# An audio tower layer with eight experts: ScalarE's tables in two blocks, the router inside the last expert branch, wider VectorE instructions

## The edit

The scores run one slot earlier (z is `t.at(3)`, one more slot in all, six `xa` buffers in place of three), and the exp of the following tile e (`t.at(2)`) stands between the second and the third unit of iteration one on ScalarE. Softplus stands before the experts' Gelus of iteration two. Each block reloads the Gelu table: four loads per slot, where there were three. On TensorE, both high products of iteration one come before both low ones; in iteration two the last branch is split, and the transposes of xf, the router, the shared units and the logits lie inside it. The refinement's high products come before the transposes of x1, and its weights are multiplied by the integration weight once, on GpSimd. VectorE's combinations work on pairs of 256 columns.

```diff
-            for t in range(-2, NT + 3):
+            for t in range(-3, NT + 3):
...
+            pool.wait_ge(stage_in[2], 16)
+            r2m = staged("r2").rearrange("p (c m) -> p c m", c=REF // P)
+            TT(r2m, r2m, pv("iw").unsqueeze(1).to_broadcast([P, REF // P, D]), ALU.mult).then_inc(set_pool, 1)
...
# TensorE, iteration one
-                    expert_control(ctl[1], 0, t, hm1_v, en1_v, hl1_g, eb1_sb, u1_ps, 2 * D)
+                    expert_hi(ctl[1], 0, t, hm1_v, 0, 2 * D)
...
-                    expert_control(ctl[0], 1, t, hm1_v, en1_v, hl1_g, eb1_sb, u1_ps, 2 * D)
+                    expert_hi(ctl[0], 1, t, hm1_v, 0, 2 * D)
+                    expert_end(ctl[1], 0, t, en1_v, 2 * D)
+                    expert_lo(ctl[1], 0, t, hl1_g, eb1_sb, u1_ps, 2 * D)
+                    expert_end(ctl[0], 1, t, en1_v, 2 * D)
+                    expert_lo(ctl[0], 1, t, hl1_g, eb1_sb, u1_ps, 2 * D)
+
+                if o.exists():
+                    passed(pe, rgh_sb, o)
+                    passed(pe, y_v, o, back=1)
+                    for w in range(2):
+                        for c in range(REF // P):
+                            mm(refined, rgp[0][:, c, :], r2[w][:, c, :], start=(w == 0 and c == 0), stop=False)
...
# TensorE, iteration two
+                if n.exists():
+                    passed(pe, hm2_v, n, per=3)
+                    passed(pe, u2_sb, n, per=BR, step=1)
+                    expert_hi(ctl[1], 1, n, hm2_v, 0, 512)
+
                 if f.exists():
                     passed(pe, xf_v, f)
                     for q in range(KD):
...
                 if n.exists():
-                    passed(pe, hm2_v, n, per=3)
-                    passed(pe, u2_sb, n, per=BR, step=1)
-                    expert_control(ctl[1], 1, n, hm2_v, en2_v, hl2_g, eb2_sb, u2_ps, 3 * D)
+                    expert_hi(ctl[1], 1, n, hm2_v, 512, 3 * D)
+                    expert_end(ctl[1], 1, n, en2_v, 3 * D)
 
                 if f.exists():
                     passed(pe, xfT_sb, f)
                     passed(pe, mv2_v, f)
                     hidden(pd, HID, w1r, range(1), xfT, KD, rh_ps)
...
+                    hidden(pb, P, w1s, range(1), xfT, KD, s1_ps)
...
+                    hidden(pa, P, w1e, range(1), xfT, KD)
+
+                    passed(pe, rh_sb, f)
+                    mm(pd[:, 0:E], rh[:, :], pv("w2r", HID), start=True, stop=True).then_inc(lg_ps, 1)
+
+                if n.exists():
+                    expert_lo(ctl[1], 1, n, hl2_g, eb2_sb, u2_ps, 3 * D)
...
# ScalarE
-                AF(sa[0:HID, :], pb[0:HID, 0:P], ACT.Gelu, bias=pv("b1s", HID))
-                AF(sb[0:HID, :], pb[0:HID, 0:P], ACT.Gelu, bias=pv("b1s", HID)).then_inc(s_sb, 1)
+                AF(sab[0:HID, :, :], pb[0:HID, 0:P].unsqueeze(1).to_broadcast([HID, 2, P]), ACT.Gelu,
+                   bias=pv("b1s", HID)).then_inc(s_sb, 1)
...
                     unit(t, 1, u1_sb, u1_ps, ctl[1], 2)
+                nc.scalar.preload_act_table_set("exp_and_others")
+                if e.exists():
+                    passed(act, smax_v, e)
+                    passed(act, eT_ps, e, back=1)
+                    AF(ex[:, :], sc[:, :], ACT.Exp, scale=-1.0, bias=nmx[:, e.s:e.s + 1],
+                       accum_out=esum[:, e.s:e.s + 1]).then_inc(ex_sb, 1)
+                nc.scalar.preload_act_table_set("gelu_and_others")
                 if t.exists():
                     unit(t, 2, u1_sb, u1_ps, ctl[0], 2)
...
-                    shared_units(n, s2_ps, s2_sb, sh2, sa2, sb2, halt2_ps, sl2_v)
+                    shared_units(n, s2_ps, s2_sb, sh2, sab2, halt2_ps, sl2_v)
+
+                nc.scalar.preload_act_table_set("softplus")
+                if m.exists():
+                    passed(act, u2_sb, m, per=BR)
+                    AF(rb[m.s][:, :, :], rb[m.s][:, :, :], ACT.Softplus).then_inc(sp2_sb, 1)
+                if t.exists():
+                    passed(act, u1_sb, t, per=BR)
+                    passed(act, x1_v, t, back=1)
+                    AF(pq[:, :, 0, :], rb[t.s][:, :, :], ACT.Softplus).then_inc(sp1_sb, 1)
+
+                nc.scalar.preload_act_table_set("gelu_and_others")
+                # then the experts' Gelus of n; the three loads that stood behind them are gone
...
# VectorE
-                    part_lo(t, gh1_sb, gl1_v, last_g, back)
-                    end_lo(t, 0, gl1_v, hm1_v, en1_v)
-                    mask_hi(t, 1, e1_sb, hm1_v, last_ps, back)
-                    end_lo(t, 1, gl1_v, hm1_v, en1_v)
+                    mask_hi(t, 1, e1_sb, hm1_v, last_ps, back)
+                    part_lo(t, gh1_sb, gl1_v, last_g, back)
+                    for j in range(2):
+                        end_lo(t, j, gl1_v, hm1_v, en1_v)
...
-                    link(V.tensor_scalar(t1[:, :], u0[n.s][:, :], nh[:, :], None, ALU.mult))
-                    V.tensor_tensor(v1[n.s][:, :], acc[:, 0, :], t1[:, :], ALU.mult)
-                    link(V.tensor_tensor(t2[:, :], acc[:, 1, :], t1[:, :], ALU.mult))
+                    link(V.scalar_tensor_tensor(vu[n.s][:, :, :], acc[:, :, :], nh[:, :],
+                                                u0[n.s][:, :].unsqueeze(1).to_broadcast([P, 2, D]), ALU.mult, ALU.mult))
...
-                link(V.tensor_tensor(yt[:, :], refined, pv("iw"), ALU.mult))
...
-                    link(V.tensor_tensor(t1[:, :], tan[m.s][:, 0, 0, :], tan[m.s][:, 0, 1, :], ALU.add))
+                    passed(dve, sp2_sb, m)
+                    link(V.tensor_tensor(tan[m.s][:, 1, :, :], rb[m.s][:, :, :], gw[:, :, :], ALU.mult))
+                    link(V.tensor_tensor(both[:, :, :], tan[m.s][:, 0:2, 0, :], tan[m.s][:, 0:2, 1, :], ALU.add))
                     # the expert masks of iteration two follow here
...
-                    link(V.tensor_tensor(t1[:, :], t1[:, :], tan[m.s][:, 0, 2, :], ALU.add))
-                    link(V.scalar_tensor_tensor(t1[:, :], t1[:, :], 0.5, v1[m.s][:, :], ALU.mult, ALU.mult))
+                    link(V.tensor_tensor(both[:, :, :], both[:, :, :], tan[m.s][:, 0:2, 2, :], ALU.add))
...
-                    passed(dve, sp2_sb, m)
-                    link(V.tensor_tensor(sp2[:, :, :], rb[m.s][:, :, :], gw[:, :, :], ALU.mult))
+                    passed(dve, u1_g, m)
+                    link(V.tensor_tensor(both[:, :, :], both[:, :, :], vu[m.s][:, :, :], ALU.mult))
...
-                    link(V.tensor_tensor(t2[:, :], sp2[:, 0, :], sp2[:, 1, :], ALU.add))
-                    link(V.tensor_tensor(t2[:, :], t2[:, :], sp2[:, 2, :], ALU.add))
-                    passed(dve, u1_g, m)
-                    link(V.tensor_tensor(t2[:, :], t2[:, :], u1[:, :], ALU.mult))
-                    link(V.tensor_tensor(t1[:, :], t1[:, :], t2[:, :], ALU.subtract))
+                    link(V.scalar_tensor_tensor(t1[:, :], both[:, 0, :], 0.5, both[:, 1, :], ALU.mult, ALU.subtract))
```

More of the change, by code:

```diff
@@ L34 @@
 BR = 3
+NX = 2 * NS
 LN_EPS = 1e-5
@@ L76, in __init__ @@
         self.low = self.n if low is None else low
+        self.x, self.turn = self.n % NX, self.n // NX
     def at(self, k):
@@ L147, in audio_layer @@
         small = sb("small", [P, 8])
-        half, hb2h, dcol, swc, omsw, ebuf = (small[:, i:i + 1] for i in range(6))
+        half, hb2h, dcol, swc, omsw, homsw, nomsw = (small[:, i:i + 1] for i in range(7))
         eps_t = sb("eps_t", [P, 1])
@@ L169, in audio_layer @@
         assert NSTAGED + 3 * 3 * D <= NWORK
-        xa = [sb(f"xa{s}", [P, D]) for s in range(NS)]
+        xa = [sb(f"xa{s}", [P, D]) for s in range(NX)]
         xT = sb("xT", [P, KD, P])
         sc = sb("sc", [P, P])
-        smx = sb("smx", [P, NS])
         nmx = sb("nmx", [P, NS])
@@ L223, in audio_layer @@
         h2c = sb("h2c", [P, 1])
-        v1 = [sb(f"v1{s}", [P, D]) for s in range(NS)]
+        vu = [sb(f"vu{s}", [P, 2, D]) for s in range(NS)]
         x1 = [sb(f"x1{s}", [P, D]) for s in range(NS)]
         x1T = sb("x1T", [P, 2 * KD, P])
-        u1 = sb("u1", [P, D])
         t1 = sb("t1", [P, D])
-        t2 = sb("t2", [P, D])
+        both = sb("both", [P, 2, D])
         x2 = sb("x2", [P, D])
@@ L247, in audio_layer @@
         stage_in = [sem(f"stage_in{i}") for i in range(len(_STAGED))]
-        x_in = [sem(f"x_in{s}") for s in range(NS)]
+        x_in = [sem(f"x_in{s}") for s in range(NX)]
         y_out = [sem(f"y_out{s}") for s in range(NS)]
@@ L423, in shared_control, with spans @@
                 last.then_inc(done, 1)
-            def expert_control(dst, j, tile, hi_v, end_v, lo_g, end_sb, done, ncols):
-                spans = [(a, min(ncols, a + 512)) for a in range(0, ncols, 512)]
-                rows = MR if j == 0 else P
[L429 to L437, removed]
+            def spans(ncols):
+                return [(a, min(ncols, a + 512)) for a in range(0, ncols, 512)]
@@ new lines, in expert_hi, with expert_end @@
+            def expert_hi(dst, j, tile, hi_v, a, z):
+                for c in range(PC):
+                    if j == 0 and a == 0 and c == 2:
```

(46 more changed lines are left out.)

93 lines of the change are left out of this document (47 added, 46 removed).

## What the kernel has to compute

```python
attn = softmax(x @ x.T / sqrt(D)) @ x                    # per segment, 128 rows
h = attn; xn = layernorm(h); h = h + xn + gate * retrieved(xn)
xf = layernorm(h)
top2 = top_k(softmax(gelu(xf @ router_w1 + b) @ router_w2 + b), 2)
v = 0; integrated = xf
for _ in range(2):
    ctx = concatenate([integrated, v])
    shared_ctrl = gelu(ctx @ shared_w1 + b) @ shared_w2 + b
    ctrl[j] = gelu(ctx @ expert_w1[e_j] + b) @ expert_w2[e_j] + b     # j = 0, 1
    # each of the three branches:  a, b, g = split(ctrl, 3)
    #   v_n = sigmoid(a) * v - softplus(b) * (x - mu);  x_n = x + 0.1 * sigmoid(g) * v_n
    x_next, v_next = weighted sum of the three branches
    halt = sigmoid(gelu(integrated @ halt_w1 + b) @ halt_w2 + b)
    integrated += halt * (x_next - integrated);  v += halt * (v_next - v)
refined = gelu(integrated @ refine_w1 + b) @ refine_w2 + b
out = h + xf + integration_weight * refined
```

## Where the time went without the edit

| what | value |
|---|---|
| time, median of 3 runs | 964.01 us (958.92 to 969.05) |
| the profiled execution's own time | 960.8 us |
| its span | 959.0 us |
| mean granted TensorE clock | 0.932 |
| TensorE matmuls busy | 802.6 us (84%) |
| VectorE busy | 693.3 us (72%) |
| ScalarE busy | 554.3 us (58%) |
| GpSimd busy | 302.6 us (32%) |
| chain that ended last, by engine | VectorE 46%, TensorE 27%, issue 15%, ScalarE 7%, GpSimd 5% |

### Its profile

The page is one execution under the profiler, slowest core; times in us unless marked ns, Lnnn a source line. Parts: engine busy times, 40 slices in busy tenths (PEclk is TensorE's granted clock), DMA queues, the critical chain, the costliest instruction groups (busy, mean ns, idle before and its releaser), DMA issues.

```text
span 959.0 us, 14857 instructions
## 1 busy us (share of the span) xinstructions
PE 802.6 (84%) x4784; PEld 665.7 (69%) x4784; DVE 693.3 (72%) x1708; ACT 554.3 (58%) x1392; POOL 302.6 (32%) x393
## 2 busy tenths in 40 slices
PE   4578888888888898888888888888888988988875
PEld 2457677776777687777777777767776776776764
DVE  3846778768678678687787686687787787786743
ACT  7355475465565655654754655656656556556555
POOL 1523234225133233333343242242332332333111
PEclk7569999999999999999999999999999999999896
DMA  8000000000000000000000000000000000000000
GB/s 323 0 6 6 6 1 12 1 12 12 1 12 12 1 12 12 1 12 11 2 12 10 3 12 1 12 12 1 12 12 1 11 8 0 7 7 0 6 7 12
DMA packets 7709, 14.40 MB, mean 15 GB/s; under 512 B 792, under 2 KB 6864, under 8 KB 7248
## 3 DMA queue, kind: packets, MB, share of 16 engines
q1 hardware_dynamic: 7632, 13.45, 3.9%
HBM read 10.30 MB, written 3.15 MB: 14 GB/s over the span
## 4 chain that ended last, share of the span: by engine, by line
DVE 46%; PE 27%; issue 15%; ACT 7%; POOL 5%; DMA 0%; POOLq 0%; DVEq 0%; ACTq 0%
PE ctl L434 7%; DVE hm_hi L928 6%; DVE work L967 6%; DVE work L1003 3%; PE ctl L443 3%; DVE gl L942 3%; PE pa L412 3%; DVE work L965 2%; DVE xf L1061 2%; ACT mexp L743 2%; POOL rs L376 2%; DVE work L1030 2%; DVE holo L1025 2%; PE pb L412 2%; ACT gh L720 2%
## 5 line engine op out<-in xcount | busy, mean ns | idle before, releaser
L335 POOL TENSOR_TENSOR hm_lo<-gl,mexp 128x256 fp32r<-128x256 f32 x144 | 121.5, 863 | 388.2 <-DVE gl L942 388.2
L434 PE MATMUL ctl<-w2e_hi,hm_hi 128*128 128x512 f32 (+1 forms) x432 | 170.1, 401 | 3.1 <-DVE hm_hi L928 1.7
L434 PE MATMUL ctl<-w2e_lo,hm_hi 128*128 128x512 f32 (+1 forms) x432 | 159.2, 380 | 0.0
L928 DVE TENSOR_TENSOR hm_hi<-ge,mexp 128x256 fp32r<-128x256 f32 x144 | 89.6, 632 | 48.6 <-ACT mexp L743 38.6
L443 PE MATMUL ctl<-w2e_hi,hm_lo 128*128 128x512 f32 (+1 forms) x432 | 112.7, 380 | 3.0
L434 PEld LDWEIGHTS ctl<-w2e_hi,hm_hi 128*128 128x128 f32 x432 | 87.8, 203 | 26.2 <-DVE hm_hi L928 14.9
L443 PEld LDWEIGHTS ctl<-w2e_hi,hm_lo 128*128 128x128 f32 x432 | 77.9, 202 | 33.7 <-POOL hm_lo L335 20.4
L713 ACT ACTIVATE ge<-pa,par 128x128 f32<-128x128 f32 x192 | 53.7, 355 | 81.8 <-PE pa L412 81.8
L434 PEld LDWEIGHTS ctl<-w2e_lo,hm_hi 128*128 128x128 f32 x432 | 88.6, 205 | 11.4
L731 ACT ACTIVATE work<-ctl 128x256 f32<-128x256 f32 (+1 forms) x144 | 68.9, 479 | 38.8 <-PE ctl L446 38.8
L412 PE MATMUL pa<-x1T,par 128*128 128x128 f32 x768 | 89.7, 275 | 0.0
(11 more groups left out here) (175 smaller groups left out, 1838.2 us busy)
## 6 DMA issues: line engine op xcount, KB each, us to landing
out_dram<-y SPq DMA_DIRECT2D x24, 128.0 KB, 1.7
work<-params_dram SPq DMA_DIRECT2D x1, 2560.0 KB, 10.4
xa<-x_dram SPq DMA_DIRECT2D x16, 128.0 KB, 2.3
work<-params_dram SPq DMA_DIRECT2D x1, 1664.0 KB, 13.9
par<-params_dram SPq DMA_DIRECT2D x1, 1280.0 KB, 16.5
xa<-x_dram SPq DMA_DIRECT2D x8, 119.0 KB
par<-params_dram SPq DMA_DIRECT2D x1, 530.5 KB, 4.6
work<-params_dram SPq DMA_DIRECT2D x1, 512.0 KB, 3.6
```

The costliest lines, as they stand in the source:

```text
L335: TT(hm[1][:, j, c, :], gl[:, c, :], pairs(tile, j, c), ALU.mult).then_inc(done, 1)
L434: mm(dst[:, a:z], hm[0][:, j, c, :], w2e[i][:, c, a:z], start=(c == 0 and i == 0), stop=False)
L928: V.tensor_tensor(hm[0][:, j, c, :], ge[:, c, :], pairs(tile, j, c), ALU.mult).then_inc(done, 1)
```

## Measured

The edit saved 5.1% of the run time.

The changed kernel takes 914.99 us (median of 4 runs, 911.22 to 915.68); the kernel before, run beside it, 963.42 us (958.92 to 969.05). The ratio is 0.9487, 95% interval 0.943 to 0.9543: 5% faster, 48 us.

What follows compares the result with a forecast made beforehand. Bound: a VectorE-TensorE-ScalarE ring, about 36 us per tile, worst at the router. Net 2.3 to 2.8 us over 24 tiles gives 55 to 67 us, less about 3 us and some TensorE waits; 56 us taken: 908 us, range 880 to 938.

Steps and rivals of the forecast that it cites:

- a ring through VectorE, TensorE and ScalarE: Steady state: no single engine full; the time is set by this chain closing once per tile, about 36 us.
- its worst stop at the router: At the router VectorE waits 4.1 us per tile for the logits and TensorE stands 2.0 us for xf.
- The logits forecast some 3.5 us earlier: 512 branch columns ahead of xf's transposes, softplus and exp no longer before xfT's copy: logits some 3.5 us earlier.
- The costs against it: Per slot a fourth table load of 1.28 us; exp and softplus blocks delaying x1T and hm_hi; gw product moved ahead.
- softplus before the experts' Gelus: Iteration two on ScalarE: softplus with its two loads ahead of the Gelus; together with the exp block, hm_hi 0.8 us later.
- its product on VectorE before the masks: Iteration two on VectorE: the gw product, 0.95 us, moves ahead of hm_hi.
- The exp block in front of the last unit of iteration one: On ScalarE, a block of 3.1 us there, hence x1T about 1 us late.
- the sum: Router gain and VectorE saving less costs: net 2.3 to 2.8 us per tile, 55 to 67 us over 24 tiles.
- VectorE's work: 512-column instructions (0.69 us against 0.85 for two of 256), yt, nmx and third w3 step gone: about 2 us less per tile.
- One more slot, with four loads, and the set-up: An extra slot with four table loads, and r2's scaling on GpSimd in the set-up, give back about 3 us.
- The prediction's rival: ScalarE's two blocks, ahead of x1T and the Gelus, cost 4 us per tile, not 1: about 980 us; slower by over 1%: 0.05.

## Review

### Why the prediction was right in its number, and where its reasons failed

The kernel went from 963.4 to 915.0 us, where 908 us was predicted. The main cause is not the one that the prediction put first. It is a shorter loop, made by VectorE's smaller arithmetic and TensorE's new order of the first iteration together, and the TensorE clock that this shorter loop keeps up. The two moves that the prediction built on are the router inside TensorE's last expert branch and ScalarE's tables in two blocks (softplus and exp, four loads per slot); as a pair they bring nothing that the kernel's time shows.

In the profiles, 54.7 us came out of the 19 steady tiles (those from the fifth to the last start of xf), and 8.6 us net went back at the ends: 15.7 us more in the pipeline's fill, ahead of the fifth xf, and 7.1 us less in its drain, behind the last one. Of the 54.7 us, about 27 us are the shorter loop: with the router's move and ScalarE's blocks both undone, a tile at full clock takes 34.47 us against 35.9 to 36.0 before, and the kernel 916.4 us. With VectorE's new arithmetic also undone it took 954.5 us, with TensorE's order undone instead 944.3 us, so the part needs both. About 15 us are TensorE's clock, which falls to half for 3.4 us in some tiles: the falls cost 1.08 us per tile on average before (13 of 19 tiles) and 0.3 us after (6 of 19). That the clock was worth some 20 us of the old time was shown by spare matmuls in TensorE's two long waits, which alone brought the kernel before from 956.0 to 938.2 us (ratio 0.979) and its 19 steady tiles from 702.6 to 682.1 us. Some 12 us are the router and the blocks as a pair, with 3 us more in the drain, and the pair loses 13 us again in the fill.

The scores one slot earlier were undone in no run. Undoing VectorE's arithmetic and undoing TensorE's order lengthen a tile at full clock by 1.0 and 0.7 us, together more than the 1.5 us that is to be explained. As far as the two add, that leaves the earlier scores no gain per tile, but no run shows it.

Where a tile's time went, from tiles at full clock (starts on VectorE, us):

| kernel | xf to logits | logits to sum of x1 | to x1 | x1 to next xf | tile |
|---|---|---|---|---|---|
| before | 7.45 | 8.54 | 5.04 | 14.97 | 36.00 |
| router and blocks undone | 7.40 | 8.32 | 4.59 | 14.16 | 34.47 |
| the same, VectorE's old arithmetic | 7.27 | 8.33 | 4.98 | 14.89 | 35.47 |
| the same, TensorE's old order | 7.56 | 8.54 | 4.64 | 14.46 | 35.20 |
| changed, router behind the branch | 7.33 | 8.32 | 4.59 | 15.66 | 35.90 |
| changed, loads in one block | 7.29 | 9.12 | 4.58 | 14.16 | 35.15 |
| changed, 256-column combinations | 4.52 | 9.10 | 4.98 | 15.06 | 33.66 |
| changed | 4.52 | 9.11 | 4.58 | 15.65 | 33.86 |

In the table "router and blocks undone" has the router behind the whole branch and ScalarE's loads in one block. The two rows below it also undo VectorE's new arithmetic, or TensorE's new order. The next two undo only the router's move, or only the blocks, and "256-column combinations" undoes VectorE's wide combinations and puts the softplus product back behind xf.

Point by point:

- The bound, a ring through VectorE, TensorE and ScalarE that closes once per tile, with its worst stop at the router: partly right. The logits did cost a 4.1 us wait per tile, and it fell to 1.7 us. But a shorter wait at one stop is no gain where the same moves lengthen the others.
- The logits forecast some 3.5 us earlier: right in kind, 2.9 us measured (7.45 to 4.52). The table shows that this needs both moves. With the loads in one block TensorE waits 2.6 us inside the branch for the copy of xfT; with the router behind the branch the early copy serves nobody. Alone, the first kernel took 964.0 us and the second 980.5 us. The clock is a good part of both losses: against the kernel with both undone, the longer tiles at full clock account for 13 of 45 us and 27 of 47 us of the steady tiles.
- The costs against it: softplus before the experts' Gelus and its product on VectorE before the masks were put at 0.8 us and 0.95 us; they measure 1.5 us together (14.16 to 15.65). The cost that was missed is 0.8 us behind the logits (8.32 to 9.11): the low products of the branch, x2's transposes and twelve hidden matmuls now stand before the transposes of the mask, 0.9 us after the mask is done. So the pair's net is 0.6 us per tile, and the step that failed is the ascription of the gain to it. The exp block in front of the last unit of iteration one, forecast to make x1T late by 1 us, shows as a wait of 0.8 us per tile on TensorE; no run gives its price alone.
- TensorE's new order of the first iteration had no term in the sum. With the router's move and ScalarE's blocks undone it is worth 0.7 us per tile at full clock (35.2 us without it, 34.5 us with it), and the falls of the clock on top.
- VectorE's work: about 2 us less per tile was forecast, 28.35 to 26.9 us busy was measured, 1.5 us. With the router's move and ScalarE's blocks undone, all of its new arithmetic was worth 1.0 us per tile at full clock, and with the clock's share 38 us of the kernel's time (954.5 against 916.4 us). The combinations alone are another matter. With those of x1 and x2 in 256 columns again, and the softplus product back behind xf, the changed kernel took 911.3 us, no more than with 512: they save 0.4 us ahead of x1, give 0.6 us back where the softplus product stands ahead of the masks, and the rest falls into the wait for the logits, which is 1.7 us with them and gone without. The saved steps at the output, the row maximum and the weights were not undone in the changed kernel, so their worth there stays open. The last instruction of 256 columns, which replaced a subtraction of 425 ns, took 641 ns, as the sum did (642 ns) that ran beside GpSimd's subtraction for u before.
- One more slot, with four loads, and the set-up: put at 3 us, measured 15.7 us in the fill. With router and blocks undone it is 2.4 us. The other 13.3 us come with the pair, and the traces say with which half: the fill is 164.8 us with neither, 168.3 us with the router's move alone, 185.7 us with ScalarE's blocks alone and 178.1 us with both. So the blocks lengthen it, and the router's place takes some of that back. The clock alone does not explain it: it was highest, 0.86 on average, in the longest fill of 185.7 us, and 0.80 in that of 178.1 us.
- TensorE's clock was no term of the sum at all. It gave 15 us: the steady tiles are 2.88 us shorter on average where 2.1 us is the difference at full clock. That, and the drain (7.1 us), offset the fill. The forecast had taken 2.3 to 2.8 us for each of 24 tiles. 56 us were forecast and 48 measured, with one term of 15 us left out on one side and one of 13 us on the other; that they nearly cancel is luck.
- The prediction's rival, that ScalarE's blocks cost 4 us per tile and the kernel takes about 980 us, did not happen with the pair whole. With the router behind the branch, the blocks' costs without their use gave 980.5 us, near the rival's time, though by 1.5 us per tile from the blocks and not 4, with 17 of 19 steady tiles at the lower clock and 23 us more than before in the fill.

What stays open: which waits bring the clock down in one tile and not in the next. The kernel with router and blocks undone had 3 falls in 19 tiles, with a wait of 1.9 us for xf in every tile; the changed one had 6, all behind its waits for x1 (1.07 us) and for x1T (0.7 to 0.8 us). What it is in ScalarE's blocks that lengthens the fill stays open, too.

### What to carry to other kernels

Cut a steady loop into tiles at a fixed instruction and write down each tile's length and granted clock before anything is costed: two tile lengths in one kernel are a term of their own, and filling all the long waits of the idle engine with spare work measures it. Filling one of the two made the kernel 0.6 or 1% slower here. Price a reordered pair of moves as a pair, at every stop of the ring, and also as two halves; here each half alone lost all the gain of the change, and both together gave nothing net. Price the fill by itself: with 24 tiles, 13 us more of fill cancel 0.6 us per tile. Most of it did not come with the deeper pipeline, which cost 2.4 us there, but with a move made for the steady tiles.

### What the runs showed of the hardware

In the kernel before, TensorE's clock fell to half (1.2 of 2.4 GHz) behind waits of about 2 us, in 13 of 19 steady tiles, and a fall cost about 1.5 us. Filling the wait for xf moved the falls to the wait for x1, and filling both (two groups of 8 matmul records, 1.89 us each, per tile) removed all of them. Shorter waits can do it too: the changed kernel had 6 falls behind a wait of 1.07 us with one of 0.8 us shortly after it, at about 1 us a fall. The Trainium skill, "TensorE: Matmul & The Clock Gate", section "HAM oscillation — how this bites in real kernels", describes the same pattern for waits that recur with each tile of a loop, where the next tile starts at the lower clock; the trace agrees in kind, with two differences: the waits of the example there are 3 to 5 us and those here 2 us or less, and the fall here comes in some tiles and not in others of the same kernel.

VectorE's instruction with two SBUF inputs of 512 columns (the weighted sum) took 0.75 us alone and up to 1.78 us beside a GpSimd instruction. Its mean rose from 1199 to 1411 ns in the changed kernel, where both of a tile's two run beside a GpSimd instruction (hm_lo or rg_lo) and not only one. The product just before them went from 1009 to 542 ns, and the three together stayed at 3.4 us per tile, so the higher mean is no loss for the tile. GpSimd's own instruction took longer as well: rg_lo went from 1291 to 1686 ns.

```profile
480.05 1.78 DVE work L967
```

```profile
L1001 DVE SCALAR_TENSOR_TENSOR work<-work,w 128x512 f32<-128x512 f32 x48 | 67.7, 1411 | 1.7
...
L346 POOL TENSOR_TENSOR rg_lo<-rg,rg_hi 128x512 fp32r<-128x512 f32 x24 | 40.5, 1686 | 34.5 <-ACT rg_hi L806 34.5
```

The Trainium skill, "SBUF — State Buffer", section "Who interferes with whom", says that a VectorE instruction with two SBUF inputs contends with a GpSimd instruction that reads SBUF; these rows agree.
